# Layer 0 cross attention of a four-layer Perceiver block: keys and values first, queries inside the batch loop, reordering on the chip

### Which function is being tuned?

```python
x = x + _L0_xattn_ref(_layernorm(x, axis=-1), ctx_1024, ctx_1024, mask, wq, wk, wv, ln_gamma, ln_beta, dense_w, dense_b)

def _L0_xattn_ref(q, k, v, mask, ...):
    em = mask[:, None, :, None]
    qh = _split_heads(_layernorm(q @ wq, ln_gamma, ln_beta))       # 16 heads of 16
    kh = _split_heads(_layernorm(k @ wk, ln_gamma, ln_beta))
    vh = _split_heads(_layernorm(v @ wv, ln_gamma, ln_beta)) * em
    q_prime = relu(qh) + EPS_K
    k_prime = (relu(kh) + EPS_K) * em
    kv = einsum('bhnd,bhne->bhde', k_prime, vh)
    z = 1.0 / (einsum('bhnd,bhd->bhn', q_prime, k_prime.sum(axis=-2)) + EPS_K)
    att = einsum('bhnd,bhde,bhn->bhne', q_prime, kv, z)
    att = att.reshape(bsz, -1, D_MODEL)      # heads x rows x 16 read as rows of 256
    out = att @ dense_w + dense_b
    return _layernorm(out, ln_gamma, ln_beta)
```

### Which lines change?

The weights of layer 0 come in three parts, keys and values first, and `x` is loaded after the first context. The query weights are centred on ScalarE inside the loop, the normalising of `x` goes to GpSimd, and the transposes, query projections and the first four tiles of attention are issued between batches of the loop. Four context buffers replace two. Values are projected with the features of two heads interleaved, so that the attention rows can be put into the order of the reshape by TensorE transposes and a 32x32 VectorE transpose, without DRAM. The output projection is done twice, with centred weights for the sum of squares and with weights and bias multiplied by gamma for the result; the bias enters as a matmul of 512 columns. The statistics of the new `x` are taken in this layer. The fillers inside it are fewer. The diff is cut.

```diff
...
+FIRST_PARTS = (0, 4 * D, 4 * D + 2 * D + 8 + P + 2 * B + 1 + C * B, 4 * D + 2 * D + 8 + P + 2 * B + 1 + C * B + 5 * D)
...
+            sp.dma_start(ctxT[0][:], core.dram["ctxT"][0]).then_inc(ctx_in[0], 16)
+            sp.dma_start(core.X[:], core.dram["x"].rearrange("(t p) d -> p t d", p=P)).then_inc(core.x_in, 16)
+            sp.dma_start(ctxT[1][:], core.dram["ctxT"][1]).then_inc(ctx_in[1], 16)
+            sp.dma_start(core.weights[0][:, FIRST_PARTS[2]:FIRST_PARTS[3]], core.dram["pack0"][:, FIRST_PARTS[2]:FIRST_PARTS[3]]).then_inc(core.rest_in, 16)
+            for b in range(2, SLOTS):
+                sp.dma_start(ctxT[b][:], core.dram["ctxT"][b]).then_inc(ctx_in[b], 16)
             load_next(sp)
-            for b in range(2, B):
-                sp.wait_ge(proj_done, b)
-                sp.dma_start(ctxT[b % 2][:], core.dram["ctxT"][b]).then_inc(ctx_in[b % 2], 16)
-
-
-            for t in range(0, NT, 2):
-                store_attention(sp, t)
-            load_attention(sp, 1)
+            for b in range(SLOTS, B):
+                sp.wait_ge(values_done, b - SLOTS + 1)
+                sp.dma_start(ctxT[b % SLOTS][:], core.dram["ctxT"][b]).then_inc(ctx_in[b % SLOTS], 16)
...
+            pool.wait_ge(x_ready, 1)
+            normalise_x(0)
+            place_left(2)
+            normalise_x(1)
...
+            def proj_keys(b):
+                pe.wait_ge(ctx_in[b % SLOTS], 16 * (b // SLOTS + 1))
                 if b >= 2:
                     pe.wait_ge(k_scaled, b - 1)
+                proj_batch(b, 0, keys_done)
+
+            def proj_values(b):
+                if b >= 2:
                     pe.wait_ge(v_ready, b - 1)
-                elif b:
-                    core.keep_busy(3, 8)
-                    pe.wait_ge(left_ready, 1)
-                for k in range(2):
-                    for half in range(2):
-                        for c in range(C):
-                            last = nc.tensor.matmul(PS[:, 2 * (b % 2) + k, half * D:(half + 1) * D], ctxT[b % 2][:, c, half * P:(half + 1) * P],
-                                                    kw[:, c, k * D:(k + 1) * D], start=(c == 0), stop=(c == 1))
-                last.then_inc(proj_done, 1)
+                proj_batch(b, 1, values_done)
...
+            def flip_rows(half):
+
+                bank = 2 * half
+                for c in range(C):
+                    pe.wait_ge(turned, 2 * half + c + 1)
+                    for n in range(2):
+                        for h in range(2):
+                            to = PS[:, bank + n, :].rearrange("p (b c g h s) -> p c h g b s", c=C, g=PAIRS, h=2, s=2)
+                            rows = AR[:, half, c, n * D:(n + 1) * D].rearrange("p (x h) -> p h x", h=2)
+                            last = nc.tensor.transpose(to[:, c, h], rows[:, h, :], core.ident[:])
+                        if c == C - 1:
+                            last.then_inc(ar_flipped, 1)
+
+            def bias(bank, row):
+                for n in range(HALF // 2):
+                    nc.tensor.matmul(PS[:, bank + n, :].rearrange("p (t d) -> p t d", d=D), core.ident, bcast(row, 1, 2), start=True, stop=False)
+
+            def project(half, bank, weights, tiles, done):
+                for n in tiles:
+                    t = HALF * half + n
+                    for c in range(C):
+                        last = nc.tensor.matmul(PS[:, bank + n // 2, (n % 2) * D:(n % 2 + 1) * D],
+                                                core.HT[:, c, t * P:(t + 1) * P], weights[:, c, :], start=False, stop=(n % 2 == 1 and c == 1))
+                    if n % 2:
+                        last.then_inc(done, 1)
...
+            core.keep_busy(7, 6)
+            proj_left()
+            for b in range(B):
+                proj_keys(b)
+                if b >= 2:
+                    kv_batch(b - 2)
+                proj_values(b)
+                if b == 0:
+                    pe.wait_ge(left_ready, 1)
+                elif b == 3:
+                    flip_x(0)
+                elif b == 5:
+                    flip_x(1)
+                elif b == 7:
+                    queries(0)
+                elif b == 15:
+                    queries(1)
+                elif b == 22:
+                    flip_queries(0)
+                elif b == 23:
+                    attend(0)
+                    attend(1)
+                elif b == 25:
+                    attend(2)
+                    attend(3)
+                elif b == 27:
+                    flip_attention(0, (0, 1, 2, 3))
+                elif b == 30:
+                    flip_queries(1)
+            pe.wait_ge(k_scaled, B - 1)
+            pe.wait_ge(v_ready, B - 1)
+            flip_rows(0)
+            kv_batch(B - 2)
+            attend(4)
+            attend(5)
+            pe.wait_ge(kv_kept, B - 2)
+            core.keep_busy(5, 4)
+            kv_batch(B - 1)
+            pe.wait_ge(k_scaled, B)
+            attend(6)
+            pe.wait_ge(dense_ready, 1)
+            pe.wait_ge(ar_copied, 2)
+            bias(0, dense_b)
+            project(0, 0, dense, range(HALF), out_done)
+            attend(7)
+            bias(4, bias_g[:])
+            project(0, 4, dense_g, (0, 1), out_g_done)
+            flip_attention(1, (4, 5))
+            flip_attention(1, (6, 7))
+            project(0, 4, dense_g, (2, 3), out_g_done)
+            flip_rows(1)
+            bias(6, dense_b)
+            pe.wait_ge(ar_copied, 3)
+            pe.wait_ge(ar_copied_dve, 1)
+            project(1, 6, dense, range(HALF), out_done)
+            pe.wait_ge(out_std, 1)
+            bias(0, bias_g[:])
+            project(1, 0, dense_g, range(HALF), out_g_done)
+            core.keep_busy(2, 6)
...
+            def out_squares(half, bank):
+                for n in range(HALF):
+                    if n % 2 == 0:
+                        act.wait_ge(out_done, 2 * half + n // 2 + 1)
+                    t = HALF * half + n
+                    last = nc.scalar.activation(wide_sq[:, t, :], PS[:, bank + n // 2, (n % 2) * D:(n % 2 + 1) * D], ACT.Square,
+                                                accum_out=oss[:, t:t + 1])
+                act_step(act, last)
+                h = slice(HALF * half, HALF * half + HALF)
+                nc.scalar.activation(ostd[:, h], oss[:, h], ACT.Sqrt, bias=core.eps6, scale=1.0 / D).then_inc(out_std, 1)
...
+                if b == 0:
+                    act.wait_ge(core.rest_in, 16)
+                    sums(2, wq, 2)
+                elif b == 1:
+                    sums(3, rest[:, 2:5, :], 4)
+                elif b == 2:
+                    subtract_means(2, wq, 2).then_inc(rest_centered, 1)
+                elif b == 3:
+                    copy_flipped(0, x_flipped, x_copied)
+                elif b == 4:
+                    subtract_means(3, rest[:, 2:5, :], 4).then_inc(rest_centered, 1)
+                elif b == 5:
+                    copy_flipped(1, x_flipped, x_copied)
+                elif b == 7:
+                    query_squares(0)
+                elif b == 8:
+                    act_step(act, query_squares(1))
+                    query_roots(0)
+                elif b == 15:
+                    query_squares(2)
+                elif b == 16:
+                    act_step(act, query_squares(3))
+                    query_roots(1)
+                elif b == 22:
+                    copy_flipped(0, q_flipped, q_copied)
+                elif b == 30:
+                    copy_flipped(1, q_flipped, q_copied)
...
+            def turn(half, c):
+                dve.wait_ge(att_flipped, 2 * half + c + 1)
+                nc.vector.transpose(AR[:, half, c, :].rearrange("p (s x) -> p s x", x=R),
+                                    PS[:, 6 + c, :].rearrange("p (j s) -> p s j", s=16)).then_inc(turned, 1)
+
+            def add_out(half, bank):
+                h = slice(HALF * half, HALF * half + HALF)
+                dve.wait_ge(out_std, half + 1)
+                dve_step(dve, nc.vector.reciprocal(orstd[:, h], ostd[:, h]))
+                for n in range(HALF):
+                    t = HALF * half + n
+                    if n % 2 == 0:
+                        dve.wait_ge(out_g_done, 2 * half + n // 2 + 1)
+                    last = nc.vector.scalar_tensor_tensor(core.X[:, t, :], PS[:, bank + n // 2, (n % 2) * D:(n % 2 + 1) * D], orstd[:, t:t + 1],
+                                                          core.X[:, t, :], ALU.mult, ALU.add)
+                return last
...
+            norm.deviations(dve)
+            dve.sem_inc(x_ready, 1)
...
+                prepare(b)
+                if b:
+                    keep(b - 1)
+                if 5 <= b < 9:
+                    shift_x(b - 5)
+                elif 10 <= b < 14:
+                    scale_query(b - 10)
+                elif 14 <= b < 16:
+                    shift_queries(b - 14)
+                elif b == 16:
+                    dve.wait_ge(rest_centered, 2)
```

(160 more changed lines are left out.)

258 lines of the change are left out of this document (120 added, 138 removed).

### What did one profiled run look like?

The page is one execution under the profiler, slowest core; times in us unless marked ns, Lnnn a source line. Parts: engine busy times, 40 slices in busy tenths (PEclk is TensorE's granted clock), DMA queues, the critical chain, the costliest instruction groups (busy, mean ns, idle before and its releaser), DMA issues. The chain is left out here.

```text
span 2059.3 us, 43242 instructions
## 1 busy us (share of the span) xinstructions
PE 1847.6 (90%) x16888; PEld 1434.1 (70%) x16888; DVE 1100.2 (53%) x2739; ACT 803.1 (39%) x2306; POOL 534.4 (26%) x592
## 2 busy tenths in 40 slices
PE   7998878999999899789999979997687899996897
PEld 6887657964677665689999857776444477654786
DVE  6775772153166536966555445556744455346501
ACT  3662261122156515324333325553500466625241
POOL 2421222300044302211122103332201466512242
PEclk9999988999999999999999989999699999997899
DMA  3223026944034210032889541111011255300296
GB/s 110 64 64 53 3 105 223 325 147 138 19 99 100 58 52 2 3 128 97 300 335 332 209 165 48 48 48 42 2 51 55 83 154 154 93 1 2 101 328 244
DMA packets 104162, 236.10 MB, mean 115 GB/s; under 512 B 26160, under 2 KB 62544, under 8 KB 97328
## 3 DMA queue, kind: packets, MB, share of 16 engines
q1 hardware_dynamic: 89536, 217.13, 31.6%
q0 software_dynamic: 5664, 15.47, 2.3%
q10 hardware_dynamic: 8784, 1.05, 0.4%
HBM read 217.34 MB, written 13.12 MB: 112 GB/s over the span
## 5 line engine op out<-in xcount | busy, mean ns | idle before, releaser
L79 PE MATMUL PS<-consts 128*128 128x256 f32 x426 | 109.3, 413 | 23.2 <-PEq L85 13.5
L1505 PE MATMUL PS<-weights,l0x_ctxT 128*128 128x256 f32 x512 | 118.9, 385 | 3.1 <-ACT l0x_vr L1587 3.1
L1958 POOL TENSOR_TENSOR l1x_probs<-l1x_probs,l1x_total 128x512 f32<-128x512 f32 x64 | 65.2, 1040 | 209.3 <-DVE l1x_total L2183 209.3
L1032 PE MATMUL PS<-l1f_xT,l1f_slot 128*128 128x128 f32 x1024 | 117.0, 275 | 0.0
L1032 PEld LDWEIGHTS PS<-l1f_xT,l1f_slot 128*128 128x128 f32 x1024 | 115.7, 192 | 0.1
L79 PEld LDWEIGHTS PS<-consts 128*128 128x128 f32 x426 | 86.7, 207 | 40.3 <-issue 19.1
L1505 PEld LDWEIGHTS PS<-weights,l0x_ctxT 128*128 128x128 f32 x512 | 94.7, 190 | 17.1 <-issue 4.3
L2690 POOL TENSOR_TENSOR l2x_probs<-l2x_probs,l2x_total 128x512 f32<-128x512 f32 x64 | 65.1, 1040 | 137.1 <-DVE l2x_total L2864 137.1
L233 ACT ACTIVATE std<-moments,eps 128x8 f32<-128x8 f32 x14 | 4.2, 301 | 241.9 <-DVEq L171 131.1
L1153 DVE SCALAR_TENSOR_TENSOR l1f_product<-PS,l1f_slot,l1f_side 128x128 f32<-128x128 f32 x128 | 36.1, 345 | 65.9 <-ACT l1f_side L1109 53.0
L3154 PE MATMUL PS<-l3x_keysT,l3x_QW 128*128 128x289 f32 x256 | 67.7, 407 | 1.7 <-issue 1.7
(11 more groups left out here) (641 smaller groups left out, 4622.8 us busy)
## 6 DMA issues: line engine op xcount, KB each, us to landing
l1f_slot<-in_experts_up_dram SPq DMA_DIRECT2D x16, 2056.0 KB
weights<-in_experts_up_dram SPq DMA_DIRECT2D x8, 2056.0 KB, 7.9
weights<-in_experts_down_dram SPq DMA_DIRECT2D x21, 640.0 KB, 5.2
weights<-in_experts_up_dram SPq DMA_DIRECT2D x10, 1024.0 KB
l1f_slot<-in_experts_down_dram SPq DMA_DIRECT2D x16, 640.0 KB, 4.3
l0x_ctxT<-in_ctxT_dram SPq DMA_DIRECT2D x32, 257.0 KB, 2.6
l1x_ctxT<-in_ctxT_dram SPq DMA_DIRECT2D x32, 257.0 KB
l2x_ctxT<-in_ctxT_dram SPq DMA_DIRECT2D x32, 257.0 KB, 2.6
```

The source lines that it names most:

```text
L79: self.nc.tensor.matmul(self.PS[:, bank, 0:2 * P], self.ident, self.consts[:, 0:2 * P], start=True, stop=True)
L1032: done = nc.tensor.matmul(PS[:, bank + a, m * P:(m + 1) * P], mat[:, c, m * P:(m + 1) * P], x, start=(c == 0), stop=(c == 1))
L1505: last = nc.tensor.matmul(PS[:, 2 * (b % 2) + k, half * D:(half + 1) * D], ctxT[b % 2][:, c, half * P:(half + 1) * P], kw[:, c, k * D:(k + ...
L1958: nc.gpsimd.tensor_tensor(p, p, bcast(total[b % 2][:, 2 * n:2 * n + 2], 2, KEYS), ALU.mult).then_inc(probs_done, 1)
```

### How fast was the old version?

| | |
|---|---|
| time, median of 3 | 2060.11 us |
| profiled execution | 2061.17 us, span 2059.3 us |
| granted TensorE clock, mean | 0.953 |
| TensorE busy | 1847.6 us (90%) |
| VectorE busy | 1100.2 us (53%) |
| ScalarE busy | 803.1 us (39%) |
| GpSimd busy | 534.4 us (26%) |
| fillers (L79) in the whole span | 109.3 us of TensorE, 426 recorded matmuls |
| key and value projections (L1505) | 118.9 us of TensorE, 512 recorded matmuls |

### Faster or slower?

Faster: a run takes 1.5% less time than it did.

The changed kernel takes 2032.09 us, the median of four runs (2031.69 to 2036.59); beside it the kernel before took 2061.76 us. The ratio is 0.9854, 95% interval [0.9825, 0.9884]; times the 2060.11 us measured first that is 2030 us, 30 us less (24 to 36 by the interval), where 19 were forecast and the range ended at 2032. The profiled execution took 2032.27 us, its span is 2030.5 us.

What follows compares the result with a forecast made beforehand. TensorE was taken to bound the batch loop, with serial chains outside it; start, loop and tail summed to 204 us against 224 for the layer, so 19 us less was expected: 2041 us, range 2032 to 2051.

Steps and rivals of the forecast that it cites:

- Moved work is not free: Batch loop: TensorE is busy throughout and has no idle time to give, so work moved into it costs its time.
- The start: Ahead of the loop: third projection at about 21 us instead of 41.16, with smaller first loads and queries (7.2 us) moved.
- The loop: Batch loop: 30 projections 111.6 us, 28 state products 16, queries, flips and first attentions 14; ends at 163 to 167 us.
- The end: Behind the loop: about 32 us of TensorE work, 3 of waits, 3 of last adds and statistics.
- The way to be slower: Batch loop: extra VectorE and ScalarE steps make 30 turns each wait 1 us for PSUM buffers; 2071 us, chance of slower 0.04.

### Why the forecast had the direction right and the gain too small

The forecast was 2041 us, 19 us less, from a sum that put the deviations of the next layer 20 us earlier; they came 32.05 us earlier, at 194.00 instead of 226.05 us, and the whole kernel took about 30 us less.

**The main cause.** The change gained time in which TensorE, the engine that bounds the layer, ran fillers or waited. In layer 0 it spent 41.2 us on fillers and stood idle for 20.4 us before the change; after it, 10.3 and 7.3 us. That is 44.0 us less, and 12.0 us of new TensorE work, the second output projection and the bias products above all, leave 32.05. The work that moved was not made cheaper: the batch loop, busy before and after for all of its window, grew by 14.5 us, while the start lost 20.6 us and the end 25.9.

Of the parts that were run by themselves the largest is the trip of the attention rows through DRAM: left out of the old kernel alone, the layer ended 14.4 us earlier. Putting the queries ahead of the loop again in the new kernel cost 10.1 us, putting the old order of loads back 2.0, and taking the second projection out again saved 4.8. These add up to 21.7 of the 32 us, if parts add, and 3.5 of the 10.1 are a slow clock behind an idle stretch that the old kernel did not have. So 10 us or more were not separated by a run. The rows show two places for them. Behind the last matmul of the one output projection the old kernel took 14.9 us to the deviations (211.17 to 226.05), the new kernel without the second projection 7.5 (181.75 to 189.24): its first half is added to `x` and its statistics are taken while the second half is projected. And two whole-tensor adds on GpSimd, which the change takes away, each held VectorE for some 5 us (rows at the end): TensorE stood idle for 3.1 us behind the first and spent 4.3 us on fillers and idle time behind the second (167.56 to 171.89 us). That these make up the rest is argued and not shown.

**Moved work is not free.** Right. The prediction said that the loop has no TensorE idle to give. With the query matmuls issued twice inside the loop the layer grew by 7.15 us for 6.8 us of matmuls, and with the bias products behind it issued twice by 6.86 us for 6.9.

**The start.** Right to half a microsecond: the third projection was expected at about 21 us and came at 20.5. The reason given beside the number, smaller first loads, was only a small part: with the old loads put back the layer lost 2.0 us. The larger one is that the queries no longer stand ahead of the loop, which the prediction named with 7.2 us of matmuls: put back there alone, they delay the first projection by 18.5 us. So the number is partly luck.

**The loop.** Its end was forecast at 163 to 167 us, the sum of its work and up to 4 us of waits, and the last projection ended at 160.87. The waits did not come. And 0.232 us a matmul, busy time divided by count, is a little more than they cost: 16 in a row reach the next work in 3.65 us (22.90 to 26.55 us in the changed kernel) and not in 3.7, because the busy time of a group includes the end of its last matmul, which the next work overlaps. The sum also counted 28 state products where the window has 30 (1440 recorded matmuls, 48 a batch), which is 1.1 us too little and hides part of this.

**The end: the step that failed.** The term that was mis-sized is the work behind the loop. It was given 32 us of TensorE work, 3 of waits and 3 of last adds and statistics, and behind these 1.9 us until the next layer's deviations start. From the end of the last projection TensorE was busy without a gap for 29.08 us, 2.00 of them fillers, so the work was 27.1 us; the adds and statistics took 3.0 us more, to 192.9, and the deviations started 1.1 us later. Windows of the changed kernel, all TensorE work and then its fillers alone:

```profile
160.87:189.95 29.08, 29.08 (x273) 22.01 (x272) 13.41 (x41) 7.56 (x29) 0.00 (x0) 1.00 0.01 1
```

```profile
160.87:189.95 29.08, 2.00 (x8) 1.62 (x9) 1.00 0.01 1
```

So 33.1 us stand against 39.9: some 5 us in the work, 1 in the waits, 1 in the start of the next layer. The pieces of the work that the prediction priced, two output projections at 7.1 us, bias products at 7.4 and transposes at 2, make 23.6 us, and they measured 23.9 from the start of one group to the start of the next. The other 8.4 us of the 32 had no price given; what is left in the rows for them, two state products and four attention tiles, measured 3.3. The 12 us that the forecast missed are these 6.8, 4.6 in the loop, whose end the sum puts at 166 us (some 3 of them are the waits that were added), and 0.5 at the start. The second projection with all eight bias products was counted as 14.5 us on the path. They take 14.0 us of TensorE (6.9 and 7.1, from group to group), but without the second projection and its four bias products, 10 us of matmuls, the layer is only 4.8 us shorter, because the VectorE passes that it replaced come back.

**The way to be slower.** It was that 30 turns of the loop each wait 1 us for VectorE and ScalarE. VectorE went from 100.46 us in 125.84 to 115.24 in 140.36, ScalarE from 80.18 to 93.13, and TensorE had no idle time in the window: VectorE and ScalarE kept up in every turn.

### What carries over to other kernels?

Count the time of the bounding engine by three sums over a stage, work, fillers and idle; a change of the order can gain the last two and, here, gained nothing of the first. Fillers in a profile that looks 90% busy are such time. For an end whose two halves run in turn, sum the bounding engine's work by the distance from one group's start to the next, not by busy times, and add a wait only where the other half has nothing to put in. A second projection that spares passes of another engine is to be priced by what comes back without it: here 4.8 us in favour of the passes, once the halves overlapped.

### What did the runs show of the hardware that I had not expected?

- **Clock after idle.** With the queries ahead of the loop TensorE was idle for 5.27 us. The granted clock was 0.50 in the next 5.41 us, the lower of its two levels (1.2 GHz), and eight recorded transposes took 1.94 us instead of the 1.04 of the changed kernel's loop. The Trainium skill (TensorE: Matmul & The Clock Gate, Part 1: The HAM clock gate) says that the array runs at 1.2 GHz when idle and at 2.4 after activity; the trace agrees, with 0.50 after the idle stretch and 1.00 from 27.5 us on. In the old kernel 24 recorded fillers stood around the same transposes, and its 32 query matmuls behind them took 7.17 us and not 8.78. That the fillers kept the clock there fits these rows, but no run took them out.
- **GpSimd adds that hold VectorE.** In the old kernel a VectorE multiply of 128x2 elements, median 161 ns, took 5.57 us and ended (40.15 us) with a GpSimd add of a row to a whole tensor (40.12 us); beside the second such add two VectorE instructions, 0.64 us together in most turns of the loop, took 5.61 us.

```profile
34.58 5.57 DVE L1658 TENSOR_TENSOR l0x_rstd<-l0x_rstd,l0x_em 128x2 f32<-128x2 f32 x1
...
35.97 4.15 POOL L1463 TENSOR_TENSOR tagged<-tagged,weights 128x2048 f32<-128x2048 f32 x1
...
163.92 5.61 DVE L1648 SCALAR_TENSOR_TENSOR l0x_KV<-l0x_shift_v,PS,l0x_kv_tmp 128x128 f32<-128x128 f32 x2
...
164.60 4.51 POOL L1470 TENSOR_TENSOR X<-X,weights 128x2048 f32<-128x2048 f32 x1
```

  The Trainium skill (GPSIMD Engine Reference, 1. Specifications) says that GpSimd shares its interfaces to the on-chip memory with VectorE and contends with its instructions that have two inputs there; the rows fit it, 5.57 us beside a 4.15 us add and 5.61 beside one of 4.51, but no run took the adds away alone. The changed kernel has both adds on VectorE, in pieces of two tiles.
